# A sequence-by-sequence kernel for two transformer layers, rewritten as a software pipeline over three sequences, with routed experts computed on sorted token tiles

## The chip, the cores and the metric

The kernel runs on one core of one Trainium2 chip. The metric is the device time of one execution in microseconds; for the kernel before, the median of three runs is 2518.81 us (2514.39 to 2518.87).

## What is computed

The input is 16 sequences of 512 tokens of width 128, in f32. Two layers follow each other; in each, attention and feed-forward read the same layer-normed input and both are added to the residual. Cut to its core:

```python
xn = layernorm(x)                                   # layer 0
h  = xn + global_attn(rmsnorm(xn))                  # 16 heads of 8, 4 kv heads, causal, rope, qk-norm
h  = h  + local_attn(rmsnorm(h))                    # the same with a window of 32
top_w, top_i = top_k(xn @ gate_w + gate_b, 2)       # 8 experts, 2 chosen
combine = softmax(top_w) scattered over the 8 experts
for e in range(8): out += combine[:, e] * (gelu(xn @ w1[e] + b1[e]) @ w2[e] + b2[e])   # hidden 512
x  = x + h + out + gelu(xn @ ws1 + bs1) @ ws2 + bs2
xn = layernorm(x)                                   # layer 1
x  = x + attn_1_head(rope(xn @ wq.T), rope(xn @ wk.T), xn @ wv.T) + routed_experts(xn)  # 2 of 8, hidden 256, 256 slots each
```

In layer 0, an expert whose combine weight is zero adds nothing to a token.

## The kernel before

Each engine has one program written by hand, unrolled over the sequences, and semaphores (`Signal`) tie the engines together. The unit of work is `body(s, l0, l1)`: it does layer 0 of sequence s, and interleaved with it layer 1 of sequence s-1. Seventeen such bodies run one behind the other (the first without layer 1, the last with layer 1 alone); a tail then does layer 1's experts for all tokens at once: rows are gathered by indirect DMA from `xn1_d`, and results are added to the output by indirect DMA.

Inside a body TensorE goes through these stages:

- `turn(0, xn, normed)`: the normed sequence is transposed (L1113), copied by ScalarE, split into an f16 high part and a low part (the low part on GpSimd, L481), and projected (L1290). VectorE applies rope and head norms (`rope`), TensorE transposes the head stacks (`turn_heads`, L1125).
- `hidden`: the first products of the layer-0 experts. All nine experts (eight routed, one shared) are computed for all 512 tokens: 36 chunks of 3 f16 matmuls with 512 columns (L1146), each chunk followed by a Gelu on ScalarE (L543). They lie beside the norms and ropes, as filler.
- The loop over 40 global units (`scores_g`, `values_g`): a unit is one block of 128 keys by 128 queries of four heads. ScalarE takes the exponential of each (L561), TensorE multiplies by V (L1204), VectorE divides.
- `second_half`: the second products of the experts, f32 128x128, 36 (token tile, expert) pairs of 4 matmuls each (L1169; the trace holds two records for each f32 matmul). Each pair is added on VectorE into `acc`, scaled by the token's combine weight (`combine`, L852).
- `y2` is normed, turned and projected, and a loop over 24 local units follows with layer 1's turn, logits and values beside it. At the end of the body stand layer 1's rotated projections, scores and products.
- `keep_warm` issues matmuls whose result is not read (L1183): 20 per body.

PSUM has eight banks: `ring` (four banks) for hidden chunks and scores, `abank`, `ybank`, `obank`, `misc` for the rest, and several stages borrow ring banks at the moments when the ring is empty (`rot_banks`, `lbank`, `as16(ring[..])`, `qkv` in banks 0 and 1). The order of the work is written out by lists of unit numbers:

```python
EXPERTS = [[0, 1, E], [2, 3, 4], [5, 6, 7]]
SECOND_G = [7 + 4 * k + 2 * h for k in range(3 * T - EARLY) for h in range(2)]
COMBINE_G = [2, 3, 5, 6] + [10 + 4 * k for k in range(3 * T - EARLY)]
```

GpSimd computes the powers of the norms (L472) and scatters layer 1's expert entries with 8 indirect DMAs per sequence (L494).

## Time and profile before

| | us |
|---|---|
| median of three runs | 2518.81 |
| the profiled execution | 2506.45 |
| its span | 2504.6 |
| TensorE matmul busy | 2153.8 (86%) |
| ScalarE busy | 1316.9 (53%) |
| VectorE busy | 1181.5 (47%) |
| GpSimd busy | 255.4 (10%) |
| period of one body, in the middle of the run | 146.5 |

The busy time of TensorE counts matmuls up to their modelled ends, and those overlap, so the pace of TensorE is read from the starts of its instructions. The span holds the setup and loads, 16 full bodies, the body with layer 1 alone and the tail. Since the bodies repeat, one of them can be read for all.

### The profile page before, as it was taken

What the parts mean: (1) busy time and instruction counts of PE and PEld (TensorE: products, weight loads), DVE (VectorE), ACT (ScalarE), POOL (GpSimd) and SP (SyncE); (2) the same over time, 40 slices, a digit from 0 to 9 for tenths busy, and PEclk for the clock granted to TensorE, in tenths of its full rate; (3) what the DMA queues carried; (4) which work ended last, traced back from release to release, by engine and by line L of the source; (5) the groups of instructions that cost most, each with busy time, mean ns of one, the idle gap of its engine ahead of it and who ended that gap; (6) DMA issues with size and microseconds to landing.
All of it is one profiled execution on the core that took longest, in us unless ns stands there. A gap on an engine that the chain in (4) does not pass through costs nothing.

```text
span 2504.6 us, 38149 instructions
## 1 busy us (share of the span) xinstructions
PE 2153.8 (86%) x14182; PEld 1313.0 (52%) x14182; DVE 1181.5 (47%) x4584; ACT 1316.9 (53%) x2297; POOL 255.4 (10%) x262
## 2 busy tenths in 40 slices
PE   2889989889899988989898898988888998988954
PEld 1454555546455554645555464555645455564533
DVE  3334554635455463544536454553645446363532
ACT  2646555564655556465554646555464655546500
POOL 0000010101001010100101010010101001010035
PEclk9999999999999999999999999999999999999967
DMA  6000000000000000000000000000000000000002
GB/s 176 1 5 5 1 14 1 9 5 10 5 1 14 1 9 5 9 5 1 14 1 10 5 6 8 1 14 1 9 5 1 14 1 10 5 10 5 1 19 29
DMA packets 52635, 27.99 MB, mean 11 GB/s; under 512 B 16729, under 2 KB 49378, under 8 KB 52450
## 3 DMA queue, kind: packets, MB, share of 16 engines
q1 hardware_dynamic: 45538, 23.37, 3.6%
q0 software_dynamic: 6912, 2.18, 0.7%
q8 instruction: 113, 1.85, 0.3%
q14 instruction: 72, 0.59, 0.1%
HBM read 16.02 MB, written 10.63 MB: 11 GB/s over the span
## 4 chain that ended last, share of the span: by engine, by line
PE 61%; issue 11%; DVE 11%; ACT 7%; POOL 6%; DMA 3%; SPq 1%; POOLq 0%; DVEq 0%; ACTq 0%
PE bank L1169 15%; PE bank L1146 9%; PE bank L1204 9%; PE bank L1197 5%; PE bank L1193 4%; PE bank L1213 3%; POOL slot_d L494 3%; PE bank L1183 3%; ACT QKT L553 3%; PE bank L1252 2%; PE bank L1227 2%; DMA slot_d<-entry,slot 1%; ACT hidT L543 1%; PE bank L1220 1%; POOL small L472 1%
## 5 line engine op out<-in xcount | busy, mean ns | idle before, releaser
L1169 PE MATMUL bank<-w,hidT 128*128 128x128 f32 x4608 | 652.2, 283 | 37.2 <-DVE acc L852 33.7
L1169 PEld LDWEIGHTS bank<-w,hidT 128*128 128x128 f32 x4608 | 572.3, 192 | 179.2 <-issue 122.8
L561 ACT ACTIVATE probs<-bank,lift 128x512 f32<-128x512 f32 (+2 forms) x1024 | 575.6, 639 | 116.3 <-PE bank L1197 110.1
L543 ACT ACTIVATE hidT<-bank,b 128x512 f32<-128x512 f32 x576 | 362.5, 706 | 155.3 <-PE bank L1146 154.7
L852 DVE SCALAR_TENSOR_TENSOR acc<-bank,cw,acc 128x128 f32<-128x128 f32 x512 | 172.4, 347 | 491.6 <-PE bank L1169 316.3
L472 POOL TENSOR_TENSOR small<-small,consts 128x4 f32<-128x4 f32 x66 | 67.1, 1016 | 1998.3 <-DVE small L721 946.5
L1204 PE MATMUL bank<-probs,V 128*32 128x512 f32 (+2 forms) x2048 | 245.5, 551 | 0.0
L1146 PE MATMUL bank<-xnT_hi,w_hi 128*128 128x512 f16 x576 | 229.8, 399 | 15.7 <-POOL xnT_lo L481 10.9
L567 ACT ACTIVATE oparts<-bank 128x384 f32<-128x384 f32 (+2 forms) x160 | 81.9, 512 | 280.2 <-PE bank L1204 280.2
L1146 PE MATMUL bank<-xnT_hi,w_lo 128*128 128x512 f16 x576 | 229.1, 398 | 0.0
L1146 PE MATMUL bank<-xnT_lo,w_hi 128*128 128x512 f16 x576 | 228.2, 396 | 0.0
L1197 PE MATMUL bank<-QKT 32*128 32x512 f16 (+2 forms) x1024 | 189.9, 358 | 9.4 <-ACT probs L561 9.4
L1193 PE MATMUL bank<-masks,ident 128*128 128x384 f16 (+2 forms) x640 | 164.0, 338 | 0.0
L866 DVE COPY oT<-bank 128x96 f32<-128x96 f32 (+2 forms) x160 | 42.3, 265 | 204.3 <-PE bank L1220 181.5
L553 ACT ACTIVATE QKT<-bank 128x640 f16<-128x640 f16 x128 | 81.0, 706 | 106.4 <-PE bank L1125 106.4
L860 DVE RECIPROCAL rden<-bank 96x16 f32<-96x16 f32 (+2 forms) x160 | 40.7, 254 | 199.4 <-PE bank L1213 199.4
L494 POOL DMA_INDIRECT slot_d<-entry,slot x128 | 125.6, 981 | 45.2 <-issue 45.2
L1197 PEld LDWEIGHTS bank<-QKT 32*128 32x128 f16 x1024 | 49.6, 91 | 144.1 <-issue 107.7
L543 ACT ACT_TABLE_LOAD x47 | 60.3, 1283 | 115.8 <-PE bank L1146 115.8
L1213 PE MATMUL bank<-consts,oparts 128*96 128x128 f32 (+2 forms) x640 | 98.9, 277 | 25.2 <-ACT oparts L567 24.8
L1183 PE MATMUL bank<-masks,ident 128*128 128x512 f16 x320 | 85.3, 382 | 39.4 <-ACT QKT L553 39.4
L1146 PEld LDWEIGHTS bank<-xnT_hi,w_hi 128*128 128x128 f16 x576 | 62.5, 109 | 104.3 <-ACT hidT L543 31.4
(198 smaller groups left out, 2555.8 us busy)
## 6 DMA issues: line engine op xcount, KB each, us to landing
x<-x_dram SPq DMA_DIRECT2D x17, 256.0 KB
xn_d<-xn SPq DMA_DIRECT2D x16, 256.0 KB, 2.3
out_dram<-out_sb SPq DMA_DIRECT2D x16, 256.0 KB, 2.4
hidT<-in_L_ffn_w_dram SPq DMA_DIRECT2D x1, 2048.0 KB
slot_d<-entry,slot POOLq DMA_INDIRECT x128
w_a<-in_L_ffn_W_dram SPq DMA_DIRECT2D x1, 1024.0 KB, 10.4
w_b<-in_L_ffn_V_dram SPq DMA_DIRECT2D x1, 1024.0 KB, 9.8
out_dram<-zero_rows_dram SPq DMA_DIRECT2D x1, 1024.0 KB, 12.0
```

Of the source, the lines that this page charges most:

```text
L494: l_scattered.inc(nc.gpsimd.indirect_dma_start(slot_d, bass.IndirectOffsetOnAxis(ap=slot[:, k, t:t + 1], axis=0), entry[:, k, t, :], None, ...
L543: evac.inc(nc.scalar.activation(hidT[:, k % 3, c, :], ring_at(evac.n)[:, :], ACT.Gelu, bias=b1[:, e, c:c + 1], scale=1.0 / W1_SCALE))
L553: heads.inc(nc.scalar.activation(QKT[:, :, t * P:(t + 1) * P], as16(ring[t % 3]), ACT.Copy))
L561: evac.inc(nc.scalar.activation(probs[:, i % (3 * KVH), 0:n], b[:, 0:n], ACT.Exp, bias=lift[:, 0:1], scale=ATT_SCALE))
L852: yused.inc(nc.vector.scalar_tensor_tensor(acc[:, t, :], yslot(k), cw[:, t, e:e + 1], (acc if k >= T else x1)[:, t, :], ALU.mult, ALU.add))
L1146: ins = nc.tensor.matmul(ring_at(use)[:, :], w[:, e, c * P:(c + 1) * P], xh[:, :], start=(w is w1_hi and xh is xnT_hi), stop=(xh is xnT_lo))
L1169: ins = nc.tensor.matmul(y, hidT[:, n % 3, c, t * P:(t + 1) * P], w2[:, e, c, :], start=(c == 0), stop=(c == HC - 1 and e != E))
L1183: nc.tensor.matmul(b[:, :], ident16[:, :], masks16[:, 0, :].unsqueeze(1).to_broadcast([P, J, P]), start=True, stop=True)
L1193: nc.tensor.matmul(dst[d], ident16[:, :], masks16[:, m, at:at + nq].unsqueeze(1).to_broadcast([P, J, nq]), start=True, stop=False)
L1197: filled.inc(nc.tensor.matmul(dst[d], QKT[rows, J, k_off:k_off + P], QKT[rows, 0:J, q0:q0 + nq], start=not mask, stop=True))
L1204: pv.inc(nc.tensor.matmul(obank[VROWS * g:VROWS * (g + 1), 0:J * nq], V[:, vblk, g, :], probs[:, first_slot + g, 0:J * nq], start=first, s ...
L1213: ins = nc.tensor.transpose(misc[0:nq, j * P:(j + 1) * P], oparts[:, blk % 2, j * nq:(j + 1) * nq], ident)
```

## The change

The program is written anew around steps k. In step k, segment A holds the global units of sequence k, beside the second norm, rope and head stacks of sequence k-1 and the turn, logits, ropes and ranks of layer 1 of sequence k-2. Segment B holds the local units of sequence k-1, beside layer 1's attention of sequence k-2 and the norm, rope and head stacks of sequence k+1. k goes from -1 to 17. Tables of unit numbers place the steps of the other sequences inside the unit loops:

```diff
-EXPERTS = [[0, 1, E], [2, 3, 4], [5, 6, 7]]
-EARLY = T
+NT = (LEN * TOPK + E * (P - 1)) // P
...
+A_RANKS, A_TURN_Y2, A_PROJECT_L, A_TURN_L1, A_LOGITS, A_VALUES = 0, 1, 3, 10, 12, 14
+A_HEADS, A_ROT, A_L_RANKS, A_CWT, A_TILES = (19, 21), (24, 28), 27, 30, 34
+A_SECONDS = {2: 4, 4: 5, 6: 6, 8: 7, 13: 8, 15: 9, 17: 10, 19: 11, 23: 12, 25: 13, 27: 14}
...
+B_TURN_X, B_PROJECT_G, B_HEADS, B_TILES = 8, 10, (19, 21), (20, 22)
```

The routed experts of layer 0 are no longer computed for all tokens. VectorE counts the choices (`count_choices`, `place_tokens`), giving each token and choice a place in NT = 15 tiles of 128 places, sorted by expert and padded to whole tiles. GpSimd scatters the normed rows to `xs_d` in DRAM (8 indirect DMAs of 128 rows), SyncE loads all 15 tiles back in one DMA of 960 KB, and TensorE turns them. The tile's expert number is loaded into registers of TensorE, and addresses of weights are computed from it:

```diff
+                nc.tensor.load(reg, ids[0:1, 0:NT])
+                for n in range(NT):
+                    at[n] = nc.tensor.snap(reg[n], min_val=0, max_val=(E - 1) * P)
...
+            def hidden(s, n):
...
+                nc.tensor.matmul(b[:, :], bias[:, bass.ds(at[n], P)], delta[:, :], start=True, stop=False)
+                for c in range(HC):
+                    for w, xh in ((w1_hi, xsT_hi), (w1_lo, xsT_hi), (w1_hi, xsT_lo)):
+                        ins = nc.tensor.matmul(b[:, c * P:(c + 1) * P], w[:, bass.ds(at[n] * HC + c * P, P)], xh[:, g % 2, k * P:(k + 1) * P],
+                                               start=False, stop=(xh is xsT_lo and c == HC - 1))
...
+            def second(s, n):
...
+                for c in range(HC):
+                    ins = nc.tensor.matmul(ybank[:, k * P:(k + 1) * P], hid[:, hid_slot(n), c * P:(c + 1) * P], w2[:, bass.ds(at[n] * HC + c * P, P)],
+                                           start=(c == 0), stop=(c == HC - 1))
```

The results leave through `y_copy` (VectorE, four per sequence) and `store_y` (SyncE) to `y_d`; GpSimd gathers them per token (`gather_results`, 8 indirect DMAs), and `combine` adds them on VectorE, 8 adds instead of 36. The shared expert stays dense: 4 chunks of hidden (`hidden_shared`), 8 halves of second products (`second_shared`).

All of TensorE's short-lived results now pass through the four-bank ring in one fixed order (`ring_order`), and ScalarE alone empties it, in that order:

```diff
+            def take(*use):
...
+                if filled.n >= R:
+                    free(1)
+                return ring[filled.n % R]
...
+            def copy_out(use, dst, lo, hi):
+                b = full(*use)
+                evac.inc(nc.scalar.activation(dst, b[:, lo:hi], ACT.Copy))
```

So rope, the rotations of layer 1, its scores and its last products are first copied to SBUF by ScalarE, and VectorE reads them there. `keep_warm` is gone. The weights of layer 1's experts share their memory with those of layer 0 and are loaded in step 16. The tail is unchanged.

How instructions move on TensorE, first in the loop of the local units. Before, the loop of one sequence (L1193, L1197 scores, L1204 values) holds halves of second products and layer 1's steps:

```order
L1193 MATMUL bank<-masks,ident 128x384 x2
L1197 MATMUL bank<-QKT 128x384 x2
L1169 MATMUL bank<-w,hidT 128x128 x2
L1213 MATMUL bank<-consts,oparts 96x128 x4
L1239 MATMUL bank<-router,xn1T 128x8 x4
L1169 MATMUL bank<-w,hidT 128x128 x2
L1193 MATMUL bank<-masks,ident 128x384 x2
L1197 MATMUL bank<-QKT 128x384 x2
```

Now, at unit 8 of the local loop of sequence k-1 (L1451, L1455 scores), the turn of sequence k+1 (L1513) and the probabilities and products of layer 1 of k-2 (L1591, L1598) stand there, with the projection of k+1 (L1528) one pair of scores later:

```order
L1513 MATMUL bank<-consts,xn 128x128 x4
L1598 MATMUL bank<-v,prT 128x128 x2
L1591 MATMUL bank<-consts,pr 128x128 x4
L1451 MATMUL bank<-masks,ident 128x384 x2
L1455 MATMUL bank<-QKT_l 128x384 x2
L1493 MATMUL bank<-consts,oparts 96x128 x4
L1528 MATMUL bank<-wg,turned 128x200 x4
```

What stood between the two loops as stages of their own (turn, projection, head stacks) has moved into the loops of other sequences.

Second, the hidden products of a routed tile, at the end of segment A. Before, a chunk is three matmuls with fixed addresses:

```order
L1146 MATMUL bank<-xnT_hi,w_hi 128x512
L1146 MATMUL bank<-xnT_hi,w_lo 128x512
L1146 MATMUL bank<-xnT_lo,w_hi 128x512
L1146 MATMUL bank<-xnT_hi,w_hi 128x512
L1146 MATMUL bank<-xnT_hi,w_lo 128x512
```

Now a tile is a bias matmul and four chunks of three, and each new weight address has a register instruction ahead of it (ISA; the first two of four chunks are shown):

```order
L1399 ISA
L1399 MATMUL bank<-delta,bias 128x512
L1402 ISA
L1402 MATMUL bank<-xsT_hi,w_parts 128x128
L1402 ISA
L1402 MATMUL bank<-xsT_hi,w_parts 128x128
L1402 MATMUL bank<-xsT_lo,w_parts 128x128
L1402 ISA
L1402 MATMUL bank<-xsT_hi,w_parts 128x128
L1402 ISA
L1402 MATMUL bank<-xsT_hi,w_parts 128x128
L1402 MATMUL bank<-xsT_lo,w_parts 128x128
```

The matmuls have a quarter of the columns, and a tile has 9 register instructions; the second products (L1422) have 4 more per tile.

Third, GpSimd's queue. Before, a sequence is:

```order
L481 TENSOR_TENSOR xnT_lo<-xnT,xnT_hi 128x512
L472 TENSOR_TENSOR small<-small,consts 128x4 x4
L491 TENSOR_TENSOR tok<-tok,consts 128x4
L494 DMA slot_d<-entry,slot 2048x2 x8
L481 TENSOR_TENSOR xnT_lo<-xnT,xnT_hi 128x512
```

Now a step is:

```order
L563 TENSOR_TENSOR small<-small,consts 128x4
L569 TENSOR_TENSOR idle<-consts 128x4
L572 DMA xs_d<-xn,slotn 1920x128 x8
L563 TENSOR_TENSOR small<-small,consts 128x4 x3
L610 TENSOR_TENSOR xnT_lo<-turned,xnT_hi 128x512
L580 TENSOR_TENSOR idle<-consts 128x4
L583 DMA yg<-y_d,slotn 128x128 x8
L589 TENSOR_TENSOR tok<-tok,consts 128x4
L592 DMA slot_d<-entry,slot 2048x2 x8
```

Two groups of 8 indirect DMAs have come in, one ahead of the norms' powers (L563) and one behind the low part of the turned sequence (L610).

## Rows read from the trace of the kernel before

**Rows 1.** The page: the span, each engine's busy time, the engines of the chain.
```profile
span 2504.6 us, 38149 instructions
...
PE 2153.8 (86%) x14182; PEld 1313.0 (52%) x14182; DVE 1181.5 (47%) x4584; ACT 1316.9 (53%) x2297; POOL 255.4 (10%) x262
...
PE 61%; issue 11%; DVE 11%; ACT 7%; POOL 6%; DMA 3%; SPq 1%; POOLq 0%; DVEq 0%; ACTq 0%
```

**Rows 2.** Busy time by stage of the period of sequence 8; columns in its first line.
```profile
core 0: us, PE busy (x) PEld busy (x) DVE busy (x) ACT busy (x) POOL busy (x), PEclk, DMA share, GB/s
1212.10:1231.00 18.90, 16.33 (x102) 9.85 (x102) 14.20 (x62) 13.19 (x21) 1.17 (x2) 1.00 0.01 1
1231.00:1271.00 40.00, 36.39 (x241) 17.05 (x240) 9.71 (x35) 26.58 (x45) 1.02 (x1) 1.00 0.03 8
1271.00:1294.00 23.00, 19.47 (x119) 12.58 (x120) 15.37 (x59) 12.46 (x21) 1.01 (x1) 0.93 0.00 1
1294.00:1324.00 30.00, 28.91 (x220) 17.64 (x219) 9.53 (x42) 15.92 (x34) 0.00 (x0) 1.00 0.00 1
1324.00:1358.60 34.60, 30.46 (x200) 22.55 (x198) 22.91 (x84) 13.47 (x24) 10.05 (x11) 1.00 0.07 16
1212.10:1358.60 146.50, 131.56 (x878) 79.68 (x878) 71.72 (x281) 81.62 (x144) 13.25 (x14) 0.99 0.03 7
```

**Rows 3.** Timeline of TensorE: start, us, engine, line, operation, tiles, count, idle before.
```profile
1212.10 1.62 PE L1290 MATMUL bank<-wg,xnT 128*128 128x200 f32 x8 [0.69 <-ACT xnT L529]
...
1271.72 0.63 PE L1146 MATMUL bank<-xnT_hi,w_hi 128*128 128x512 f16 x1
...
1272.14 0.63 PE L1146 MATMUL bank<-xnT_hi,w_lo 128*128 128x512 f16 x1
...
1338.23 1.05 PE L1169 MATMUL bank<-w,hidT 128*128 128x128 f32 x8
...
1358.57 1.62 PE L1290 MATMUL bank<-wg,xnT 128*128 128x200 f32 x8 [0.69 <-ACT xnT L529]
...
2238.49 1.62 PE L1290 MATMUL bank<-wg,xnT 128*128 128x200 f32 x8 [0.69 <-ACT xnT L529]
```

**Rows 4.** The chain that ended last, in order of time: start, us, what.
```profile
63.15 0.29 PE bank L1125 x5
...
66.01 1.04 PE bank L1183 x4
...
1186.09 3.24 PE bank L1146 x15
...
1223.19 3.57 PE bank L1169 x32
...
2388.42 2.12 DMA slot_d<-entry,slot
...
2430.46 2.73 DMA table<-slot_d
```

**Rows 5.** Timeline of TensorE's weight loads, in the loop of the local attention.
```profile
1151.22 0.11 PEld L1183 LDWEIGHTS bank<-masks,ident 128*128 128x128 f16 x2 [0.17 <-issue]
```

**Rows 6.** Groups by line and form: out<-in, shape, count | busy us, mean ns | idle, releaser.
```profile
L1169 PE MATMUL bank<-w,hidT 128*128 128x128 f32 x4608 | 652.2, 283 | 37.2 <-DVE acc L852 33.7 <-issue 2.7 <-ACT hidT L543 0.8
...
L543 ACT ACTIVATE hidT<-bank,b 128x512 f32<-128x512 f32 x576 | 362.5, 706 | 155.3 <-PE bank L1146 154.7
...
L543 ACT ACT_TABLE_LOAD x47 | 60.3, 1283 | 115.8 <-PE bank L1146 115.8
...
L529 ACT ACTIVATE xnT<-bank 128x512 f32<-128x512 f32 x16 | 9.6, 597 | 188.7 <-PE bank L1113 177.0 <-issue 11.7
...
L852 DVE SCALAR_TENSOR_TENSOR acc<-bank,cw,acc 128x128 f32<-128x128 f32 x512 | 172.4, 347 | 491.6 <-PE bank L1169 316.3 <-PE bank L1173 168.7
...
L494 POOL DMA_INDIRECT slot_d<-entry,slot x128 | 125.6, 981 | 45.2 <-issue 45.2
```

**Rows 7.** The page: DMA issues, KB each, us to landing.
```profile
w_a<-in_L_ffn_W_dram SPq DMA_DIRECT2D x1, 1024.0 KB, 10.4
```

More of the change, by code:

```diff
@@ new lines, with hid_slot, ring_order, put @@
+GROUPS = (range(0, 4), range(4, 8), range(8, 12), range(12, NT))
+def hid_slot(n):
+    return 4 + n if n < 8 else n - 8
+def ring_order(seqs):
+    order = []
+    def put(k, name, off, first, n):
+        if 0 <= k + off < seqs:
+            order.extend((name, k + off, j) for j in range(first, first + n))
+    for k in range(-1, seqs + 2):
+        for name, off, units, steps, ends in (("g", 0, UNITS_G, A_USES, AB_USES), ("l", -1, UNITS_L, B_USES, BA_USES)):
+            put(k, name, off, 0, 2)
+            for i in range(units):
+                if i % 2 == 0 and i + 2 < units:
+                    put(k, name, off, i + 2, 2)
+                for use in steps.get(i, ()):
+                    put(k, *use)
+            for use in ends:
+                put(k, *use)
+    return order
@@ L979, in body @@
[L979 to L985 removed]
+                                oT_copy(global_block(s, q), q * P, P)
+                    if has(l) and i == 0:
+                        attended_l(l)
@@ L1065, in _ @@
+            for k in range(-1, seqs + 2):
+                segment_a(k)
+                segment_b(k)
+            whole_counts()
             v.wait_ge(table_in, 16)
@@ new lines, in scores @@
+            def scores(name, s, i, QKT, g0, k_off, q0, nq, mask):
+                assert order[filled.n] == (name, s, i)
+                if filled.n + 2 > R:
+                    free(2)
+                dst = [ring[(filled.n + d) % R][:, 0:J * nq] for d in range(2)]
+                if mask:
+                    m, at0 = mask
+                    for d in range(2):
+                        nc.tensor.matmul(dst[d], ident16[:, :], masks16[:, m, at0:at0 + nq].unsqueeze(1).to_broadcast([P, J, nq]),
+                                         start=True, stop=False)
+                for d in range(2):
+                    rows = slice(32 * (g0 + d), 32 * (g0 + d) + 32)
+                    filled.inc(nc.tensor.matmul(dst[d], QKT[rows, J, k_off:k_off + P], QKT[rows, 0:J, q0:q0 + nq],
+                                                start=not mask, stop=True))
@@ new lines, in scores_g, with scores_l, values_products @@
+            def scores_g(s, i):
+                qt, g, kt = GLOBAL_UNITS[i]
+                scores("g", s, i, QKT_g, g, kt * P, qt * P, P, (0, 0) if kt == qt else None)
+            def scores_l(s, i):
+                b, g = LOCAL_UNITS[i]
+                q0, nq, k0 = LOCAL[b]
+                scores("l", s, i, QKT_l, g, k0, q0, nq, (1, q0 - k0))
+            def values_products(last, unit, nq, V, vblk, first, stop):
+                evacuated(*last)
+                for g in range(KVH):
+                    pv.inc(nc.tensor.matmul(obank[VROWS * g:VROWS * (g + 1), 0:J * nq], V[:, vblk, g, :],
+                                            probs[:, (unit + g) % (3 * KVH), 0:J * nq], start=first, stop=stop))
@@ new lines, in project_out, with turn @@
+            def project_out(t, w, upto):
+                pe.wait_ge(oT_sb.sem, upto)
+                return nc.tensor.matmul(abank[:, t * P:(t + 1) * P], oT[:, t * P:(t + 1) * P], w[:, :], start=True, stop=True)
+            def turn(use, src, sig):
+                b = take(*use)
+                for t in range(T):
+                    pe.wait_ge(sig.sem, sig.at(use[1], t + 1))
+                    ins = nc.tensor.transpose(b[:, t * P:(t + 1) * P], src[:, t, :], ident)
+                filled.inc(ins)
```

1804 lines of the change are left out of this document (990 added, 814 removed).

## Prediction

> **What bounds the kernel now.** I began with the page [rows 1]: TensorE is busy 86% of the span and makes up 61% of the chain; 39% of the chain is other engines or issue. So TensorE is the bound, but not alone. The question is where the other work stands ahead of it. For that I cut one period by stage [rows 2]. The period comes from two equal starts, 1212.10 and 1358.57, and from 1212.10 to 2238.49 there are seven, 146.6 us each [rows 3]. In the two attention loops (the second and fourth stage) TensorE is idle 3.6 of 40 us (9%) and 1.1 of 30 us (4%). In the three stages around them, where norm, rope, head stacks and layer 1's attention pass from engine to engine, it is idle 2.6 of 18.9, 3.5 of 23 and 4.1 of 34.6 us (12 to 15%). Over the period that is 14.9 us idle of 146.5. In the third stage the granted clock is 0.93; two hidden matmuls start 0.42 us apart there [rows 3], where 15 others take 3.24 us, 0.216 each [rows 4]. That is the 1.2 GHz level after the idle end of the global loop, and costs 0.07 of 23 us, 1.6 us. ScalarE is busy 81.6 us of the period and VectorE 71.7 [rows 2].
>
> Busy time overstates TensorE's load, so I price its work by starts: a 512-column f16 matmul 0.216 us; a 128x128 f16 transpose 0.058 (5 in 0.29); a record of a 128x128 f32 matmul 0.112 in a long row (32 in 3.57) [rows 4], 0.1415 as the mean of all 4608 [rows 6].
>
> **TensorE, removed, for a sequence.** Of 36 hidden chunks only the 4 shared ones stay: 32 x 3 x 0.216 = 20.7 us. Of 36 second products 32 go: 256 records x 0.1415 = 36.2. `keep_warm`: 20 x 0.216 = 4.3. Together 61.2 us.
>
> **TensorE, added.** A routed tile's hidden products are one matmul of 512 columns and 12 of 128: 0.216 + 12 x 0.058 = 0.91 us, if nothing but the array counts. But its sequencer must also pass 9 register instructions for each tile, and no row of before has one on TensorE. Bounds: nothing, because TensorE's queue covers them; or 0.17 us each, the "issue" gap ahead of a weight load [rows 5]: 9 x 0.17 + 0.91 = 2.4 us a tile. I take 1.2 us, near the lower end, because the transposes of [rows 4] keep 0.058 us for a weight load and a matmul, so the sequencer is faster than 0.03 us an instruction, and 26 instructions at that and 9 at about 0.05 (an estimate between 0.03 and the gap) make 1.2. 15 tiles: 18.0 us. The Trainium skill's page "TensorE: Matmul & The Clock Gate", section "Wait — 56ns, not 53.3ns?", speaks against this part: where the sequencer's microcode handles a matmul it spends about 62 ns on it, which becomes the bound for short ones. If the 9 register instructions and the 13 weight loads of a tile cost that, a tile takes 1.36 us, an estimate from that page, and the time below would be some 41 us more; no run here shows it yet.
>
> Second products come as whole tiles of 8 records: between 0.89 (8 of the long row) and 1.05 us [rows 3], I take 1.0, 15 tiles, 15.0 us; 4 register instructions stand in each and hide behind the f32 passes. Turning 15 tiles and counting ranks: some 19 x 0.112 = 2.1 us. Together 35.1 us, so TensorE's own work falls by 26.1 us.
>
> **What is left.** 146.6 - 26.1 - 14.9 (idle) - 1.6 (clock) = 104.0 us of TensorE work in a step. The stages that stood between the loops are now inside them, so the idle share should be that of the loops rather than of the stages. But the other engines fill up. ScalarE loses 17 Gelus x 0.63 (362.5 / 576) = 10.7 us and 2 of 6 table loads x 1.28 [rows 6], and gains the copies that VectorE read from PSUM before: about 25 times the 0.6 us of a 512-wide copy [rows 6], 15 us. 81.6 - 13.3 + 15 = 83 us. VectorE loses 36 combines x 0.34 [rows 6] = 12.1 us, and gains 8 of them, five 0.69 us-wide PSUM reads, four low parts, and some 25 small steps of 0.19 us for the places: again about 70. So ScalarE goes from 56% to 70% of a step, with one strict order for a ring of four banks. I take an idle share of 12%, between the 9% of the global loop and the 15% of the worst stage: 104.0 / 0.88 = **118 us** a step. With 4% and 0.91 us tiles it is 99.6 / 0.96 = 104 us.
>
> **GpSimd and the DMAs.** An indirect DMA costs 1.33 us of its queue ((125.6 + 45.2) / 128) [rows 6]; 24 instead of 8 make 32 us, with the powers under 40 of 118: not the bound. The routing has to arrive: places about 10 us into segment A, 8 x 1.33, landing 2.1 [rows 4], load of 960 KB about 10 us (1024 KB took 10.4) [rows 7]: 33 us, and the tiles are turned at unit 34 of 40, about 42 us in. Its cover is 9 us. The gathers and layer 1's scatters (21 us) follow the low part of the turned sequence in segment B with some 40 us left. I cost all of it at nothing.
>
> **Ends.** Step 0 can start at 70 us: the first attention now stands at 66.0 [rows 4], and 4 us are for twelve more setup steps and the ranks, which step 0 waits for. Step 0 has no neighbours: 40 us as the global loop [rows 2], and 40 for segment B with 11 tiles at its end. Step 1 lacks sequence k-2: T - 6. Steps 2 to 15: 14 T. Step 16: 13 us of tiles and a stage of 23, then a local loop of 30: 66. Step 17, layer 1 alone up to the last scatter: 22 + 12. The tail from the table's load is 2504.6 - 2430.5 = 74 us [rows 1, 4], unchanged. Sum: 70 + 80 - 6 + 66 + 34 + 74 + 15 T = 318 + 15 T. With T = 118 that is 2088 us of span. The profiled execution took 2506.45 us, 1.9 above its span, and the median is 1.005 of that: (2088 + 1.9) x 1.005 = **2100 us**, 0.83 of the time before.
>
> **Rivals.**
> 1. *The loops stay as good as the local loop is now* (4% idle, register instructions free): T = 104, 318 + 1560 = 1878, so 1889 us. For it: nothing of the old stages is left. Against: ScalarE at 70 to 80%. Chance 0.13.
> 2. *The ring takes the place of the stages as the wait.* Each turn, projection, head stack and rope now takes a place in ring order, so when VectorE is late with one, TensorE stands in front of it, and ScalarE behind, though scores are ready. Segment A has about 41 us of VectorE work in a 45 us loop and B the same, and head stacks are due at units 19 and 21 in both. Some 38 such uses at 0.5 us each would be 19 us: T = 137, 2387 us. For it: those stages are the idle ones [rows 2]. Chance 0.14.
> 3. *GpSimd's DMAs are late.* Decides once an indirect DMA costs over 2.4 us instead of 1.33 (9 us over 8 DMAs), then TensorE waits at the tiles, and the gathers hold up the combine at the start of A. At 3.5 us each I get 8 and 14 us late, T = 140, 2432 us. Against it: 128 of them beside a working VectorE kept a mean of 981 ns [rows 6]. The Trainium skill's page "SBUF — State Buffer", section "Who interferes with whom", is the reason to name it: descriptors written by GpSimd are starved while VectorE copies in its two-port modes, and each sequence has three times as many now; the trace disagrees so far by that mean. Chance 0.03.
> 4. *Slower: the register instructions stall the weight loads*, in `hidden` and `second`, 9 x 15 + 4 x 15 = 195 a step. Without them T is 99.6 / 0.88 = 113. The kernel is no faster once (2504.6 - 318) / 15 = 146 us is reached, at 33 / 195 = 0.17 us each, the upper bound of [rows 5]; at 0.2 us T = 152, 2613 us. Against it: the queue lets TensorE run ahead. Chance 0.04.
>
> **How the numbers follow.** My own case (T from 105 to 130) has 0.66. The range takes it and half of rivals 1 and 2: T = 104 to 132, 1890 to 2310 us, and about 2 in 10 are outside. Within 0.2% (5 us, what a measurement can tell here) only an accident would land: 0.01. Slower: rival 4, 0.04. Faster: 0.95.
>
> **What would show it.** Steps 2 to 15 repeat every 118 us. L1146's successor for the shared expert has 12 matmuls a sequence, the routed tiles 180 of 128 columns that start 0.06 to 0.1 us apart; a spacing of 0.2 us or more would be rival 4. TensorE's busy share rises to about 90% with ScalarE near 70%. Waits of TensorE for VectorE's stacks and for ScalarE's evacuations name rival 2, waits for `xs` or `yg` rival 3. I am wrong in the main if the step is over 132 us, and wrong in the ends if the step is 118 and the sum is off by more than 40 us.

## The result, and the profile after

The changed kernel takes **2112.3 us** (median of 4 runs, 2108.24 to 2116.47) against 2517.97 for the kernel before on the same chip: ratio 0.839, 95% interval 0.837 to 0.841. Predicted were 2100 us, with a range of 1890 to 2310, faster. Ratios leave disturbed runs out, so that for some kernels below the ratio is lower than the median suggests.

The page of the changed kernel, the lines that answer to [rows 1]:

```profile
span 2112.9 us, 41263 instructions
...
PE 1758.9 (83%) x13574; PEld 1132.0 (54%) x13574; DVE 1110.6 (53%) x4381; ACT 1319.6 (62%) x2521; POOL 535.2 (25%) x548
...
PE 68%; ACT 10%; DVE 9%; issue 9%; POOL 1%; DMA 1%; SPq 1%; POOLq 0%; ACTq 0%; DVEq 0%
```

TensorE's busy time fell by 395 us and its idle time from 350.8 (2504.6 - 2153.8) to 354.0 us: the span fell by as much as TensorE's work did. In the chain DVE, ACT and POOL together went from 24 to 20%, TensorE from 61 to 68%.

The steps, by the first matmul of the projection for the global attention (L1528, once a sequence; [rows 3] have the same for before), in a timeline of TensorE:

```profile
223.45 0.84 PE L1528 MATMUL bank<-wg,turned 128*128 128x200 f32 x4
...
1183.80 1.01 PE L1528 MATMUL bank<-wg,turned 128*128 128x200 f32 x5
...
1303.32 1.01 PE L1528 MATMUL bank<-wg,turned 128*128 128x200 f32 x5
...
1784.40 0.84 PE L1528 MATMUL bank<-wg,turned 128*128 128x200 f32 x4
```

One step is 1303.32 - 1183.80 = 119.5 us; the mean of the 13 from 223.45 to 1784.40 is 120.1 (two of them take 122 to 123). That step cut into stretches, as in [rows 2]: segment B behind its unit 10, the tiles at its end, segment A's loop, its end, and the next B in two pieces:

```profile
core 0: us, PE busy (x) PEld busy (x) DVE busy (x) ACT busy (x) POOL busy (x), PEclk, DMA share, GB/s
1183.80:1205.50 21.70, 17.93 (x152) 12.60 (x150) 17.61 (x67) 12.30 (x28) 15.25 (x16) 0.92 0.18 51
1205.50:1219.00 13.50, 13.50 (x160) 11.34 (x161) 6.65 (x26) 8.90 (x16) 0.00 (x0) 1.00 0.00 1
1219.00:1258.00 39.00, 37.25 (x278) 23.62 (x276) 23.64 (x94) 29.24 (x54) 10.74 (x10) 1.00 0.20 61
1258.00:1267.00 9.00, 8.81 (x57) 3.25 (x55) 4.17 (x19) 7.41 (x15) 0.00 (x0) 1.00 0.07 22
1267.00:1285.00 18.00, 14.64 (x117) 8.68 (x109) 7.12 (x34) 13.33 (x24) 1.04 (x1) 1.00 0.00 1
1285.00:1303.30 18.30, 13.83 (x91) 8.65 (x92) 7.91 (x31) 10.59 (x27) 4.50 (x6) 1.00 0.06 16
1183.80:1303.30 119.50, 105.96 (x841) 68.14 (x840) 67.12 (x269) 81.78 (x158) 31.54 (x33) 0.99 0.11 33
```

TensorE is idle 13.5 of 119.5 us, 11.3%. It is spread unevenly: 1.75 of 39 us in segment A's loop (4%), nothing in the tiles at the end of B, and 3.8, 3.4 and 4.5 us in the three pieces around segment B's start and loop (17 to 24%). What it waits for in this step, from the view of waits (us in total, times, longest):

```profile
PE bank L1591 <- ACT pr L799: 4.7, 4, 2.2
PE bank L1493 <- DVE oT L1117: 2.6, 1, 2.6
PE bank L1493 <- ACT oparts L660: 1.2, 1, 1.2
PE bank L1585 <- ACT probs L648: 1.1, 1, 1.1
PE bank L1412 <- issue: 1.1, 1, 1.1
PE bank L1546 <- ACT probs L648: 1.1, 1, 1.1
```

L1591 turns layer 1's probabilities, L1493 the sums of a block of attention. The first stands behind ScalarE's exponential. The second stands once behind VectorE's copy of the turned output (`oT_copy`), which is queued behind the rope lengths, and once behind ScalarE's copy of the sums. L1412's wait is TensorE's own: it is the first matmul behind the load of 15 addresses into registers. The wait of 2.6 us, in the timeline of TensorE:

```profile
1189.24 1.06 PE L1422 MATMUL bank<-w,hid 128*128 x8
1190.14 0.49 PE L1451 MATMUL bank<-masks,ident 128*128 128x384 f16 x2
...
1193.51 0.64 PE L1493 MATMUL bank<-consts,oparts 128*96 128x128 f32 x4 [2.62 <-DVE oT L1117]
1193.99 1.67 PE L1422 MATMUL bank<-w,hid 128*128 x8
1195.45 0.85 PE L1451 MATMUL bank<-masks,ident 128*128 128x384 f16 x2
```

The second products of a tile, eight records, take 0.90 us up to the next instruction ahead of the wait (1189.24 to 1190.14) and 1.46 behind it (1193.99 to 1195.45): TensorE has fallen to its 1.2 GHz level, which is the 0.92 of the first stretch.

The groups that answer to [rows 6] (busy us, mean ns | idle before):

```profile
L1422 PE MATMUL bank<-w,hid 128*128 x1920 | 269.5, 285 | 1.5 <-DVE yo L1065 1.5
...
L674 ACT ACTIVATE hid<-bank 128x512 f32<-128x512 f32 x240 | 141.7, 597 | 107.8 <-PE bank L1402 107.6
...
L572 POOL DMA_INDIRECT xs_d<-xn,slotn x128 | 138.6, 1083 | 44.4 <-issue 44.4
```

### The profile page after: what moved, and what is told of

Same layout as the page of the kernel before. It is cut to its first block, busy times and chain, and to the rows that moved or that the text cites. A ratio compares the mean times of both kernels' runs of the same rounds, so it can differ in the third digit from the quotient of the medians.

```text
span 2112.9 us, 41263 instructions
## 1 busy us (share of the span) xinstructions
PE 1758.9 (83%) x13574; PEld 1132.0 (54%) x13574; DVE 1110.6 (53%) x4381; ACT 1319.6 (62%) x2521; POOL 535.2 (25%) x548
## 4 chain that ended last, share of the span: by engine, by line
PE 68%; ACT 10%; DVE 9%; issue 9%; POOL 1%; DMA 1%; SPq 1%; POOLq 0%; ACTq 0%; DVEq 0%
PE bank L1471 9%; PE bank L1422 9%; PE bank L1402 9%; PE bank L1455 6%; PE bank L1493 4%; ACT probs L648 4%; PE bank L1451 4%; PE bank L1572 3%; PE bank L1399 3%; PE bank L1585 2%; PE bank L1412 2%; PE bank L1435 2%; PE bank L1507 2%; ACT pr L799 2%; PE bank L1390 1%
## 5 line engine op out<-in xcount | busy, mean ns | idle before, releaser
L563 POOL TENSOR_TENSOR small<-small,consts 128x4 f32<-128x4 f32 x64 | 65.6, 1025 | 1122.0 <-DVE small L1089 652.3
L1422 PE MATMUL bank<-w,hid 128*128 x1920 | 269.5, 285 | 1.5 <-DVE yo L1065 1.5
L1422 PEld LDWEIGHTS bank<-w,hid 128*128 128x128 f32 x1920 | 242.3, 197 | 45.3 <-issue 45.2
L1402 PE MATMUL bank<-xsT_hi,w_parts 128*128 128x128 f16 x1920 | 220.5, 223 | 0.5
L674 ACT ACTIVATE hid<-bank 128x512 f32<-128x512 f32 x240 | 141.7, 597 | 107.8 <-PE bank L1402 107.6
L1402 PEld LDWEIGHTS bank<-xsT_hi,w_parts 128*128 x1920 | 173.3, 97 | 44.1 <-issue 4.1
L1402 PE MATMUL bank<-xsT_lo,w_parts 128*128 128x128 f16 x960 | 193.1, 220 | 0.0
L1471 PE MATMUL bank<-probs,V_g 128*32 128x512 f32 x1280 | 172.4, 611 | 12.5 <-ACT probs L648 12.5
L1451 PE MATMUL bank<-masks,ident 128*128 128x384 f16 (+2 forms) x640 | 171.3, 351 | 6.7 <-ACT probs L648 4.0
L1493 PE MATMUL bank<-consts,oparts 128*96 128x128 f32 (+2 forms) x640 | 103.6, 285 | 62.2 <-DVE oT L1117 39.1
L572 POOL DMA_INDIRECT xs_d<-xn,slotn x128 | 138.6, 1083 | 44.4 <-issue 44.4
L583 POOL DMA_INDIRECT yg<-y_d,slotn x128 | 134.0, 1047 | 37.8 <-issue 37.8
L1455 PE MATMUL bank<-QKT_g 32*128 32x512 f16 x640 | 124.9, 390 | 9.9 <-ACT probs L648 9.9
L1493 PEld LDWEIGHTS bank<-consts,oparts 128*96 128x96 f32 (+2 forms) x640 | 65.9, 131 | 90.7 <-DVE oT L1117 62.0
L1591 PE MATMUL bank<-consts,pr 128*128 128x128 f32 x160 | 31.3, 295 | 78.4 <-ACT pr L799 78.4
```

Source lines behind the costliest of these rows:

```text
L572: g_scattered.inc(nc.gpsimd.indirect_dma_start(xs_d, bass.IndirectOffsetOnAxis(ap=slotn[:, s % 2, k * T + t:k * T + t + 1], axis=0), xn[:, ...
L583: y_gathered.inc(nc.gpsimd.indirect_dma_start(yg[:, k, t, :], None, y_d, bass.IndirectOffsetOnAxis(ap=slotn[:, s % 2, k * T + t:k * T + t ...
L674: evac.inc(nc.scalar.activation(hid[:, hid_slot(n), :], b[:, :], ACT.Gelu, scale=1.0 / W1_SCALE))
L1402: ins = nc.tensor.matmul(b[:, c * P:(c + 1) * P], w[:, bass.ds(at[n] * HC + c * P, P)], xh[:, g % 2, k * P:(k + 1) * P], start=False, stop ...
L1422: ins = nc.tensor.matmul(ybank[:, k * P:(k + 1) * P], hid[:, hid_slot(n), c * P:(c + 1) * P], w2[:, bass.ds(at[n] * HC + c * P, P)], start ...
L1451: nc.tensor.matmul(dst[d], ident16[:, :], masks16[:, m, at0:at0 + nq].unsqueeze(1).to_broadcast([P, J, nq]), start=True, stop=False)
```

## The experiments

Theory: TensorE's work sets a step, and the new order makes it so. Rivals: the work removed is the whole gain and the order none; the order is the gain; ScalarE or VectorE is the bound. A second question came up with the first four runs: what the clock gives and takes. All times are medians, ratios are to the kernel before on the same chip; the changed kernel's is 0.839 (0.837 to 0.841). "Unit" is a step of an attention loop. In the cuts of the edits, `...` stands for lines left out, and indentation is left out too.

### Work and order apart

**e2_old_order_less_work**, the kernel before with some 26 us a sequence less for TensorE (25.9 by the sum of its expectation). Left out: two of three matmuls of each routed hidden chunk, two of four in two thirds of the routed second products.

```diff
-for w, xh in ((w1_hi, xnT_hi), (w1_lo, xnT_hi), (w1_hi, xnT_lo)):
+for w, xh in ((w1_hi, xnT_hi), (w1_lo, xnT_hi), (w1_hi, xnT_lo)) if e == E else ((w1_hi, xnT_lo),):
...
+less = e != E and k % 3 != 2
-for c in (0, 1) if h == 0 else (2, 3):
+for c in ((0,) if less else (0, 1)) if h == 0 else ((2,) if less else (2, 3)):
...
```

> The kernel before in its old order, with TensorE's expert work cut by 25.9 us a sequence (of the 32 routed hidden chunks one matmul of three stays, 64 x 0.216 = 13.8; of two thirds of the routed second products two matmuls of four stay, 86 x 0.1415 = 12.1); everything else, 36 Gelus and 36 combines included, stays. It is what the change takes off TensorE (26.1 us in the prediction), without the pipeline. Kernel before 2518 us, changed kernel 2112. If the removed work is all of the gain but the idle time stays: 17 x 25.9 = 440 us less, 2078 us, and the new order is worth nothing. My theory, that half or more of the removed work was cover for other engines in the old order (9% idle in the global loop, 12 to 15% in the stages): 13 us a sequence or less, 2297 us or more. Rival at the other end: the old order is bound by its stages' chains and gives under 5 us a sequence, over 2430 us.

Measured: 2498.0 us (2495.8 to 2500.29), ratio 0.994. 16 x 25.9 = 414 us of work are gone (the 440 expected counted 17 sequences) and 16 us of time. Its page and its windows of one sequence, cut at the same places as [rows 2]:

```profile
PE 1937.0 (78%) x11750; PEld 1120.5 (45%) x11750; DVE 1179.1 (47%) x4584; ACT 1309.7 (53%) x2297; POOL 257.8 (10%) x262
```

```profile
1200.90:1221.80 20.90, 14.56 (x74) 7.63 (x74) 14.29 (x62) 13.52 (x21) 3.15 (x4) 0.84 0.01 1
1221.80:1260.50 38.70, 35.11 (x229) 15.71 (x228) 9.51 (x34) 26.48 (x45) 0.61 (x1) 1.00 0.03 7
1260.50:1286.80 26.30, 16.67 (x84) 11.45 (x85) 15.58 (x59) 13.15 (x21) 1.01 (x1) 0.73 0.00 1
1286.80:1315.40 28.60, 27.19 (x195) 15.13 (x193) 9.17 (x41) 15.00 (x34) 0.00 (x0) 0.95 0.00 1
1315.40:1347.70 32.30, 25.00 (x145) 18.09 (x145) 23.06 (x86) 13.18 (x25) 8.69 (x10) 0.95 0.07 18
1200.90:1347.70 146.80, 118.54 (x725) 68.01 (x725) 71.61 (x281) 81.33 (x144) 13.46 (x15) 0.91 0.02 6
```

A sequence takes 146.8 us as before. About half of the 414 us went into idle time: 557.5 (2494.5 - 1937.0) instead of 350.8 us. The other half never left busy time, which fell by 217 us only: the clock fell to a mean of 0.899 (0.97 before), to 0.84 and 0.73 in the stages between the loops, and what stayed there ran slower. The waits of TensorE in that sequence show what took the place of the work: 3.7 us for VectorE's head stacks (1.4 in the sequence of [rows 2]), 3.3 for ScalarE's Gelus at L1146, 3.3 for VectorE's `y` and 2.7 for GpSimd's low part (0.7 before). So in those stages the expert work had been cover, for the chains of the other engines and for the clock. How much of the time a steady clock would have given back is not shown: no run here has the old order with less work and the clock of before.

**e10_new_order_old_load**, the changed kernel with 116 idle matmuls a step (their result is not read) in front of the scores:

```diff
...
+for _ in range(4 if name == "g" else 3):
+    nc.tensor.matmul(ring[filled.n % R][:, :], ident16[:, :], masks16[:, 0, :].unsqueeze(1).to_broadcast([P, J, P]), start=True, stop=True)
```

> The changed kernel with TensorE's removed work put back as idle matmuls: 4 of 512 columns ahead of each pair of scores in segment A, 3 in B, 20 x 4 + 12 x 3 = 116 a step, 116 x 0.216 = 25.1 us (the change takes 26.1 off). It is the new order with the old load of TensorE, the fourth corner beside the kernel before, the changed kernel, and the old order with less work (2498 us). Theory: in the new order TensorE bounds the step, so the load counts nearly in full, less what falls into the 13.5 us of idle time and the 1.7 us of half clock: a step of 131 to 143 us, 2112 + 17 x (11.5 to 23.5) = 2308 to 2512 us; I take 2400. Rival: the order alone is the gain and the load hides as it did in the old one: under 2250 us. Rival: the load holds the ring and the other engines fall behind: over 2540 us.

Measured: 2429.9 us (2428.58 to 2430.78), ratio 0.967, clock 0.973. With the runs of before that makes four corners:

| | work of before | some 26 us a sequence less |
|---|---|---|
| old order | 2518 | 2498 |
| new order | 2430 | 2112 |

Less work alone brings 16 us (on its own chip), the order alone about 87, both together 406. In the new order 16 x 25.1 = 402 us of work cost 318 us, four fifths; in the old order 414 us are worth 16. This is the main finding, and it settles the first question for the theory: neither factor alone is the gain. Two limits of the table: "order" here takes in the routing with its registers and DMAs, and the idle matmuls of e10 stand in front of the scores, not where the expert work stood.

### What bounds a step of the new order

**e1_fixed_tiles**: no address from registers on TensorE. Tile n takes the weights of expert n mod 8, so the output is that of other experts.

```diff
-nc.tensor.load(reg, ids[0:1, 0:NT])
 for n in range(NT):
-    at[n] = nc.tensor.snap(reg[n], min_val=0, max_val=(E - 1) * P)
+    at[n] = n % E * P
...
```

> The changed kernel, but tile n always takes the weights of expert n mod 8, so TensorE issues no register instruction and no load of registers (195 fewer a step, and one load); the output is that of other experts, the work of the array is the same. Changed kernel 2112 us. My sum of the prediction (a tile 0.91 us without register instructions, 1.2 with): 15 x 0.3 = 4.5 us a step, 17 x 4.5 = 76 us, 2036 us. If TensorE's queue hides nearly all of them (tiles start 0.89 us apart in the trace while TensorE runs ahead and 1.15 where it does not; I count a third of the tiles as the latter, plus 1.1 us of the issue gap behind the register load): 15/3 x 0.25 + 1.1 = 2.4 us a step, 2072 us. [...] Rival: TensorE does not bound these stretches and nothing changes, 2112 us.

Measured: 2124.8 us (2121.94 to 2130.57), ratio 0.845 (0.843 to 0.846): slower than with the registers, with a clock of 0.929 to 0.935 instead of 0.953 to 0.962. The chain of the tiles at the end of B, first of the changed kernel and then of this run:

```profile
1206.85 0.23 PE bank L1399
1207.07 0.95 PE bank L1402 x12
...
1208.47 0.21 PE bank L1399
1208.68 0.67 PE bank L1402 x12
...
1218.13 0.23 PE bank L1399
1218.35 0.93 PE bank L1402 x12
```

```profile
1447.77 0.22 PE bank L1398
1447.98 0.67 PE bank L1401 x12
...
1458.16 0.67 PE bank L1401 x12
1458.83 0.21 PE bank L1398
```

With registers a tile takes 0.88 us where TensorE's sequencer is ahead and up to 1.18 where it is not, 1.03 as the mean of the 11 there; without them all take 0.89. So the registers cost 0.14 us a tile, 2.1 us a step, and the load of the addresses another 1.1 (L1412's issue gap, absent in this run). Those 3.2 us did not shorten the kernel: most of its steps take 119.1 to 119.5 us, with two stretches at 1.2 GHz in each where the changed kernel has one, and three take 126.6 to 126.7, with another 20 us at 1.2 GHz in them.

**e5_one_newton_step**: VectorE relieved of 12 instructions in a row (rougher lengths of q and k).

```diff
-for _ in range(3):
+for _ in range(1):
```

> The changed kernel with one Newton step in place of three for the lengths of queries and keys (rougher q and k): 12 VectorE instructions in a row fewer in a sequence, 6 in each segment, about 3 us of VectorE's time in each. Theory: the head stacks and what is queued behind them (the copy of the turned output, for which TensorE waits 2.6 us at its longest wait but one, with a half clock after it) come 3 us earlier: 2.6 us and about 2 us of clock a step, 17 x 4 = 68 us, 2044 us. Rival: VectorE is not on the path except there and TensorE then waits for ScalarE: 2100 us. If nothing changes, 2112 us, VectorE is no limit of this order at all.

Measured: median 2148.2 us (2122.09 to 2166.5), ratio 0.844 (0.843 to 0.846); the clock was 0.922 to 0.949. The wait for `oT_copy` fell as expected, from 39.1 to 20.9 us in the run. Its timeline of TensorE and its windows at the start of segment A, in a step of 126.6 us:

```profile
1233.74 0.41 PE L1546 MATMUL bank<-before,consts 128*128 128x40 f32 x2 [1.07 <-ACT probs L648]
...
1235.47 0.61 PE L1455 MATMUL bank<-QKT_g 32*128 32x512 f16 x2 [0.50 <-ACT probs L648]
1236.01 2.08 PE L1422 MATMUL bank<-w,hid 128*128 x8
```

```profile
1231.00:1235.00 4.00, 2.90 (x17) 1.24 (x14) 0.01 (x1) 3.88 (x6) 1.04 (x1) 1.00 0.02 4
1235.00:1239.00 4.00, 3.53 (x15) 3.09 (x16) 2.71 (x15) 2.36 (x6) 0.20 (x1) 0.52 0.00 0
1239.00:1243.00 4.00, 4.00 (x19) 3.58 (x18) 0.00 (x0) 1.86 (x5) 1.91 (x2) 0.50 0.05 16
1243.00:1247.00 4.00, 4.00 (x19) 2.16 (x18) 0.00 (x0) 1.86 (x3) 3.07 (x4) 0.50 0.15 49
```

The waits there, 1.07 and 0.50 us, are those that the changed kernel has at the same place (L1546 at 1221.95 and L1455 at 1223.69), where its clock stays at 1.00. Here it stays at 1.2 GHz for 12 us and more with TensorE busy throughout. So relief ahead of the place left the same small gaps, and this time the clock fell behind them. The Trainium skill's "TensorE: Matmul & The Clock Gate", section "A second HAM failure mode: psum-queue depth-cycling", tells of a kernel that cycles through PSUM banks and whose TensorE idles for short moments between groups of matmuls often enough for the clock gate to oscillate. The fall here behind gaps of 1.07 and 0.50 us agrees with that; why equal gaps left the clock alone in the changed kernel, neither the page nor a run here says.

**e3_layer1_later**, **e6_exp_earlier** and **e7_copy_before_lengths** attack the waits of L1591 and of `oT_copy` by position. They move work to another unit and leave its amount. In e3 VectorE's maxima, reciprocals and `finish` move along; in e6 `l_exp` goes with the first of the two conditions and the copy of the turned result stays with the second.

```diff
-B_SCORES, B_TURN_PROBS, B_PV = (0, 2, 4, 6), (3, 5, 7, 9), (6, 8, 10, 12)
+B_SCORES, B_TURN_PROBS, B_PV = (0, 2, 5, 7), (4, 6, 8, 10), (7, 9, 11, 13)
```

> The changed kernel with layer 1's attention in segment B spread: scores at units 0, 2, 5, 7 (0, 2, 4, 6), turned at 4, 6, 8, 10 (3, 5, 7, 9), values at 7, 9, 11, 13 (6, 8, 10, 12), VectorE's maxima and reciprocals with them. The turn of the probabilities is the longest wait of TensorE in a step, 4.7 us in 4 waits. Theory: it is the exponential behind VectorE's maximum that is one unit late, so half to all of the 4.7 goes: 17 x 3.5 = 60 us, 2052 us. Rival: TensorE waits at the next turn, or ScalarE at 68% is behind all of it: 2105 to 2125 us.

```diff
-if has(l) and i in B_TURN_PROBS:
-    qt = B_TURN_PROBS.index(i)
+if has(l) and i + 1 in B_TURN_PROBS:
+    qt = B_TURN_PROBS.index(i + 1)
...
+if has(l) and i in B_TURN_PROBS:
+    qt = B_TURN_PROBS.index(i)
```

> The changed kernel; on ScalarE alone layer 1's exponential stands one unit earlier in segment B (units 2, 4, 6, 8) than the turn of its result on TensorE (3, 5, 7, 9); before both were in the same unit, so that TensorE stood at the turn until ScalarE had passed the exponentials of that unit. The spread of three units in the run before this one left 62.7 of 78.4 us of these waits. Theory: this wait (4.7 us a step) goes, and at an equal clock a step takes 115 us instead of 119.5: about 2045 us. Rival 1: other waits take its place (ScalarE is 68% busy): 2105 us or more at the same clock. Rival 2: the waits go but TensorE's clock falls in more stretches, each 3.4 us at half clock and 1.7 us lost, as in the two runs that took work or waits away: 2080 to 2150 us.

```diff
-if has(s + 1) and i == 12:
+if has(s + 1) and i == 13:
     rope_lengths("proj_g", s + 1, small[:, EPS1, :])
```

> The changed kernel; on VectorE alone the lengths of queries and keys (15 small instructions in a row) stand at unit 13 of segment B, behind the copy of the turned output, instead of at unit 12 ahead of it. TensorE's wait of 2.6 us for that copy, once a step, ends, and the stretch of 3.4 us at half clock behind it with it: 2.6 + 1.7 = 4.3 us a step, 2040 us, if no other stretch falls. Rival: the head stacks come later, TensorE waits 2 us or more for them at units 19 and 21, or the clock falls elsewhere: 2100 to 2130 us.

Measured: 2131.4 us (0.847, 0.845 to 0.848), 2134.7 (0.845, 0.840 to 0.851) and 2157.2 (0.859, 0.855 to 0.862). The waits of L1591 went from 78.4 us in the run to 62.7 in e3 and 51.4 in e6; in e7 the wait for `oT_copy` is gone and 40.6 us of waits for the divided output (`otok`) have come, 3.5 us at the longest: the lengths now stand ahead of the division instead. The clock is lower in e3 (0.940 to 0.946) and e7 (0.928 to 0.938), and in e6 it is 0.936 to 0.957; the interval of e6 overlaps that of the changed kernel, so e6 can't be told from it. No single wait of TensorE was worth its length. The expected gains of 60 to 72 us all failed: what went was a wait, what came was another wait or half clock. The table of pieces below shows in what shares.

### Filling the waits

**e8_keep_warm** and **e9_fill_all_waits** leave all waits and put idle matmuls in front. In e9 `FILL_A` and `FILL_B` give the number of idle matmuls by unit of segment A and B.

```diff
+def keep_warm(n):
+    for _ in range(n):
+        nc.tensor.matmul(abank[:, :], ident16[:, :], masks16[:, 0, :].unsqueeze(1).to_broadcast([P, J, P]), start=True, stop=True)
...
+if i == 14:
+    if has(s):
+        pe.wait_ge(attn_g_used.sem, attn_g_used.at(s, 1))
+    keep_warm(10)
```

> The changed kernel with 10 idle matmuls of 512 columns (10 x 0.216 = 2.2 us) on TensorE ahead of unit 14's turn of the sums in segment B, where it waits 2.6 us for VectorE. All waits stay. Theory: the wait is filled, the stretch at half clock behind it goes (1.7 us a step, 16 of them): 2085 us, and the granted clock rises from 0.957 to about 0.97. Rival: the matmuls are in the way or the clock falls all the same: 2112 to 2150 us.

```diff
+FILL_A, FILL_B = {1: 4, 3: 4}, {3: 8, 5: 3, 7: 3, 9: 2, 14: 8}
...
```

> The changed kernel with idle matmuls of 512 columns on TensorE (0.216 us each) in front of its waits, each fill no longer than the wait behind it: 4 and 4 at units 1 and 3 of segment A, 8, 3, 3, 2 and 8 at units 3, 5, 7, 9 and 14 of segment B; 32 a step, 6.9 us, of some 11 us of waits. Theory: in the run with 8 to 10 of them at unit 14 alone the stretches at half clock were gone from 16 of 18 steps, but a step still took 119.5 us, since ScalarE (the sums of unit 18) held TensorE there. So the waits bound the step, not the clock: steps stay at 119.5 and only the longer ones (123) go: 2095 to 2110 us, granted clock at or above 0.97. Rival: the fill is in the way, each of the 6.9 us counts in full or in half: 2170 to 2230 us. Rival: the fill takes the half clock away and with it the time, 1.7 us a step and more: 2075 us.

Measured: 2137.4 us for e8 (0.847, 0.842 to 0.851), 2175.9 for e9 (0.865, 0.861 to 0.869). The windows of a step of e8 that match the first two and the last of the changed kernel above:

```profile
1198.80:1220.50 21.70, 18.82 (x163) 12.91 (x161) 17.58 (x67) 12.25 (x28) 15.24 (x16) 1.00 0.19 50
1220.50:1234.00 13.50, 13.49 (x158) 11.22 (x157) 6.68 (x26) 8.89 (x16) 0.00 (x0) 1.00 0.01 2
...
1198.80:1318.40 119.60, 106.92 (x851) 68.43 (x850) 67.13 (x269) 81.76 (x158) 31.52 (x33) 1.00 0.11 33
```

The clock is 1.00 where it was 0.92, and the stretch still takes 21.7 us. TensorE gets ahead in it and then waits: 0.9 and 0.8 us for VectorE and, as before, 1.2 us for ScalarE's copy of the sums. VectorE is busy 17.6 of these 21.7 us in both kernels, 81%. This piece of segment B is bound by the chain of VectorE and ScalarE; the half clock there cost next to nothing. e8 lost its time in its early steps (130.8 us for one of them); from the seventh on all but one take 119.4 to 119.6. In e9 most steps take 122.8 us or more (mean 123.4, against 120.1): about half of the 6.9 us of fill is in the way, as the first of its rivals said.

**e11_fill_and_relief** and **e12_less_fill** put e6, e5 and the fill together, e12 with `FILL_A, FILL_B = {3: 3}, {3: 4, 14: 4}`.

> The fill of all waits, one Newton step in place of three (rougher q and k), and layer 1's exponential one unit earlier, in one kernel. Alone the second gained 1.6 us a step by the trace up to the start of segment A and lost them there to a stretch at half clock; the third gained about 1.3 in segment B and lost them the same way. Theory: with the waits filled the clock stays and both gains stay: 119.5 - 2.9 = 116.6 us a step, about 2060 us. Rival: the fill or ScalarE takes the gains: 2100 us or more.

> As the run with the fill and the relief, but with a third of the fill: 3 idle matmuls at unit 3 of segment A, 4 and 4 at units 3 and 14 of segment B; 11 a step, 2.4 us, where that run had 32, 6.9 us, some 3 us of which its trace shows in the way (0.9 at the start of A, 1.1 at unit 3 of B, 0.7 and more behind). Changed kernel 2112 us, that run 2106. Theory: the fill that was in the way is the rest of the gain, a step of about 116.5 us at a clock that stays: 2060 to 2070 us. Rival: with less fill the stretches at half clock come back, 1.7 us each, one or two a step: 2100 to 2130 us, with a granted clock of 0.95 or less.

Measured: 2106.0 us (2099.3 to 2114.43; 0.837, 0.834 to 0.840) and 2111.1 (2104.08 to 2118.59; 0.840, 0.838 to 0.843). e11 had a clock of 0.962 to 0.971, above that of the changed kernel, and spent the gain on its fill; e12 had less fill and the clock of the changed kernel, 0.954 to 0.962. Neither can be told from the changed kernel. e11 is better than e5 alone (ratio 0.844, 0.843 to 0.846), e12 hardly. Whether it was the fill that held the clock isn't shown, since no run has both reliefs without a fill. No run here beats the changed kernel by more than the noise.

**Where the gains went** can be read from the timelines of TensorE, with each step cut at three starts: the projection at unit 10 of B (L1528 in the changed kernel), the first scores of A (L1455) and the shared expert's first matmul, behind the load of the addresses (L1412). Medians of the last 13 steps between two projections, in us:

| | unit 10 of B to A | A, up to the shared expert | from there to unit 10 of B |
|---|---|---|---|
| changed kernel | 36.0 | 50.9 | 32.6 |
| e8, idle matmuls at unit 14 | 36.0 | 50.9 | 32.7 |
| e5, VectorE relieved | 34.5 | 52.6 | 33.9 |
| e6, exponential earlier | 36.6 | 52.5 | 32.9 |
| e7, lengths behind the copy | 37.4 | 52.3 | 32.6 |
| e12, both reliefs, less fill | 34.8 | 53.2 | 31.6 |
| e1, no registers | 35.5 | 51.4 | 32.4 |
| e10, load put back | 37.6 | 65.8 | 36.0 |

The pieces have different limits. In the first, half clock costs nothing (changed kernel against e8), and with VectorE relieved it is 1.5 us shorter: VectorE's chain binds it. The middle piece is TensorE's. It takes 50.9 to 51.1 us wherever the changed kernel, e5 or e6 has no half clock in it, 52.4 to 52.7 with one stretch of 3.4 us at half clock, and 56.9 to 57.1 with the long one of e5. So e12 gains 1.2 and 1.0 us in the outer pieces and gives 2.3 back in the middle one, where its clock is 0.97: 1.7 by the half clock and 0.65 for three idle matmuls. e1 has such a stretch in its middle piece in nearly every step too, which takes back what the registers would have saved there. And of the load that e10 puts back, 14.9 of 16.4 us count in the middle piece and 5.0 of 8.6 in the two others. No run changes the amount of ScalarE's work, so how far ScalarE binds the third piece isn't shown.

### The DMAs of GpSimd

**e4_scatters_twice** scatters the rows once more, to a second table, ahead of the real ones.

```diff
-for k in range(2):
+for j, k in ((0, 0), (0, 1), (1, 0), (1, 1)):
...
-            xs_d, bass.IndirectOffsetOnAxis(
+            xs_d if j else xs2_d, bass.IndirectOffsetOnAxis(
```

> The changed kernel with 8 more indirect DMAs a sequence, ahead of the 8 that scatter the normed rows (the same rows to a table that nobody reads). The routing chain gets 8 x 1.08 = 8.7 us longer, or about 10 with what lies between two of them. Changed kernel 2112 us. My prediction gave the chain 9 us of cover; its trace shows 17 (the 960 KB have landed at 1247 and are turned at 1265). By the trace nothing changes: 2105 to 2120 us. By the 9 us of the prediction TensorE would wait up to 1 us a step: 2130 us. Rival: GpSimd's other work behind them (powers, the low part of the turned rows) is late as well: over 2180 us.

Measured: 2118.1 us (2114.02 to 2121.12), ratio 0.842 (0.838 to 0.845), no difference that can be told. From the fourth projection on its steps take 119.3 to 119.8 us. TensorE waits for the rows once, 3.4 us in step 0, and never again.

## Why the prediction held, and where its steps were off

**Work removed and added.** I had 104.0 us of TensorE work in a step. Measured are 105.96 busy, with 1.7 us of half clock in it (0.08 of 21.7): 104.2. Within it a routed tile takes 1.03 us instead of 1.2: the registers cost 0.14 us a tile where my sum had 0.3, while the wait for the load of addresses, 1.1 us a step, was no term of mine at all. Second products, by their starts, take 0.89 to 1.09 us a tile at full clock, 0.96 in the mean, taken as 1.0. The cheaper tiles save 2.6 us against my sum and the total is right all the same, so nearly 3 us of other work, which these runs don't name, make up for them: that much of the agreement is luck. My estimate of 1.36 us a tile took the 62 ns that the Trainium skill's "TensorE: Matmul & The Clock Gate", section "Wait — 56ns, not 53.3ns?", gives for a matmul handled in the sequencer's microcode, and put it on register instructions and weight loads, of which the section does not speak; at 1.03 us it isn't borne out.

**The idle share**, the term on which most hung: 12% taken, 11.3% measured. The mean was right and its picture wrong. I had placed all loops between the 9% of the old global loop and the 15% of the old stages. Segment A is at 4%, though it holds layer 1's projections and the routing. Segment B is at 17 to 24% outside its tiles. In the piece behind its unit 10 the rope and head stacks for the next sequence keep VectorE at 81%, and in the loop ahead of it, where VectorE is busy 40 to 43%, layer 1's attention makes TensorE wait for ScalarE. That is rival 2 in one half of the step, at about 12 us and not 19, with the layer 1 turn as the largest wait and not the head stacks that I named. Rival 2 also gave each segment 41 us of VectorE work, which does not fit my own total of about 70; measured are 27.8 us from 1219 to 1267, that is in segment A, and 39.3 in the rest of the step.

**The clock.** I took the 1.6 us of half clock as removed with the stages. There are 1.7 us again, behind another wait, and they are most of what a step of 119.5 us has over my 118. The mean clock fell from 0.970 to 0.957. This term was wrong and small; the experiments show that half clock, where it falls into segment A, takes back what a relief saves elsewhere.

**The other engines.** ScalarE 83 us forecast, 81.8 measured; VectorE about 70, 67.1; GpSimd under 40, 31.5.

**GpSimd and the DMAs.** The rows of the routing's way, the scatters and the turn of the first four tiles, in the timelines of GpSimd and TensorE; its segment A began at 1219.1:

```profile
1227.30 1.05 POOL L572 DMA_INDIRECT xs_d<-xn,slotn  x1 [0.53 <-issue]
...
1239.66 0.98 POOL L572 DMA_INDIRECT xs_d<-xn,slotn  x1 [0.30 <-issue]
```

```profile
1264.82 0.66 PE L1390 MATMUL bank<-consts,xs 128*128 128x128 f32 x4
```

The first DMA starts 8.2 us into A (places forecast at 10), and the eight take 13.3 (10.6 forecast: one of them took 2.56 us and one issue gap 2.00), the load of 960 KB in 4.9 (10 forecast, where it was mis-sized). The rows are there at 1247, so the cover is 18 us instead of 9, and e4 used up half of it unseen. The scatter of rows costs 1.08 us each in the mean beside 0.98 before, far from the 2.4 us of rival 3. The starving of GpSimd's descriptors that I had named with it isn't seen in that mean; which mode VectorE copied in, no trace here shows.

**Ends and sum.** The first scores stand at 68.7 us, forecast 70; from the table's load at 2035.1 to the end it is 77.8 us, forecast 74. With 318 + 15 x 120.1 the formula gives 2119, and the span is 2112.9. So the ends were 6 us too long, mostly by step 1 (105.5 us, where T - 6 gives 114), with step 0 at 85 us instead of 80. A step was 2 us too short, 31 us over 15 of them. Together the span came out 25 us over the 2088 forecast. The stated 2100 is nearer to the measured 2112.3 only because it adds 12 us for the way from span to median, as in the three runs of before; here the median is 0.6 us below the span. That half of the closeness is luck.

**What the prediction did not say.** It priced 26.1 us of removed work as 26.1 us of time and the idle time as a share that the new order would set. The runs show that the first holds only together with the second: in the old order as much is worth 1 us a sequence. It gave one idle share to the whole step, where the pieces have different limits.

## What to carry to other kernels

Ask of removed work what it covered: if the stages around it are chains between engines, cut work came back here as idle time and half clock, and only a new order cashed it in (16 us for the one, 87 for the other, 406 for both). Before pricing a wait or a stretch at half clock, find which engine binds that piece of the step: the 1.7 us of half clock in a piece in which VectorE is 81% busy were worth nothing (e8), and the same 1.7 us in segment A counted in full (e5, e12). Where an engine's clock depends on its gaps, look at the granted clock beside every verdict, since a kernel with less work can be slower.
